# Attention and expert layer on Trainium2: score products on 32-row array tiles, three exponent banks

## The chip, the cores and the metric

The kernel runs on the 8 cores of one Trainium2 chip. Each core handles 2 of 16 batch entries and all of the weights; the cores don't talk to each other. The metric is the time of the slowest core in microseconds of the device.

## The reference

`x` is 16 x 512 x 128 (batch, tokens, channels). Two layers follow each other, each with a residual connection:

```
n = layernorm(x)
Q, K, V = lora_linear(n)        # x W^T + b + x A^T B^T / 8, each 512 x 128, 16 heads of 8
scores  = Q K^T / sqrt(8) + 0.5**head * (key position - query position)
a       = softmax(scores) V
x       = x + n + rezero * lora_linear(a)
m = layernorm(x)
gates   = softmax(m gate_w + gate_b), the two largest of 8 experts kept
x       = x + sum over experts e: gate[e] * (relu(m w1[e] + b1[e]) w2[e] + b2[e])
```

All of it is float32. A head is 8 wide and a row of scores 512 long, so for each batch entry there are 16 x 512 x 512 scores.

## The kernel before

**Stacks.** The score products take `float32r` operands, which keep fewer bits than float32, so Q and K are each split in a high and a low part, and a product over 128 rows adds high x high, high x low and low x high at once. `Qst` and `Kst` hold for each group of 4 heads (`J = 4`, 4 groups a batch entry, 8 groups a core) 128 rows by 512 tokens: 3 parts of 32 rows (4 heads x 8), and 32 rows of constants (`CONST_AT`): 8 for each head, which carry the position term and, in `MAX_ROW` and the row after it, minus the row's maximum, high and low. The first group is made by a projection with stacked weights; for the others whole projections (`project_whole`) are split on ScalarE (`split_hi`) and GpSimd (`split_lo`), and SyncE places the parts in the stacks with 6 DMAs a group (`place_group`).

**One head out of four.** A product over the stack would add up the four heads. So `own` holds for each head a copy of the K stack in which `head_mask` has made the other heads' rows zero: 4 copies of 128 x 512 for each group, in a ring of 4 groups. They are built in `build_own`, on VectorE and ScalarE for group 0, on ScalarE for groups 1 and 2 (`ACT_OWN`), on GpSimd for groups 3 to 7 (L377).

**Slots.** A step is one group and 128 tokens; there are 32 steps. Each has two passes. In the maximum pass `score` (L520) makes 4 products of 128 queries x 512 keys, one for each head in PSUM banks 0 to 3, and VectorE takes the maxima of two banks in one instruction (`take_max`, L845). After four steps the maxima are transposed on TensorE (`max0`, ...), negated and split (L729 on ScalarE, L849 on VectorE) and put in the stack of Q by two DMAs of SyncE (L332). `LAG = 6` slots later the exponent pass begins: `score_t` (L536) makes the transposed scores, 128 keys x 512 queries, with the maximum already taken off; ScalarE takes the exponential (`exp_tile`, L737) into `probs`, and one slot later `weigh` (L552) multiplies the values into one context bank, four heads on four 32-column tiles of the array. A column of ones in the values gives the sums. The order of TensorE in a slot t (step t of the maximum pass, w = t - 6 of the exponent pass) is

```
score_t 0 | score 0, score 1 | max transpose (every 4th slot) | score 2 | score_t 1 |
score 3 | score_t 2 | weigh(w - 1) | score_t 3 | small products of the slot
```

Transposed scores use banks 4 and 5 in turn; from tile `LATE_B` (slot 32, when the maximum pass is over) on, banks 0 to 3. Bank 6 is the context, bank 7 holds all small products (`SMALL`), one after the other: transposes, value projection, output projection, gate logits. Each engine works its queue strictly in the order that is written; a wait on a semaphore holds up all behind it. So slots 0 to 5 have only the maximum pass, slots 6 to 31 both, slots 32 to 38 only the exponent pass and, in 36 and 37, the first two experts' hidden layers of batch entry 0. `copy_ctx` on ScalarE (L745) takes a full context bank to SBUF at the start of slots 15, 23, 31 and after slot 38.

**Experts.** After the slots 16 experts (8 for each batch entry) follow: hidden layer with three `float32r` products for each half (L578 to L580), ReLU on ScalarE (L800), second layer in float32 (L652), weighted sum on VectorE (L923). The hidden halves lie in the ring of `probs` (`H_RING`).

Of the kernel before, what the change touches and what calls it, by code (L numbers as in the profile page):

```python
# [27 lines left out]
P = 128  # L28
# [26 lines left out]
CONST_AT = PARTS * PART_ROWS  # L55
MAX_ROW = CONST_AT + 2
K_RING = 4
# [4 lines left out]
B_BANK, B_RING = 4, 2  # L62
CTX_BANK, SMALL_BANK = 6, 7
LATE_B = J * (STEPS - LAG)
# [3 lines left out]
ACT_OWN = 2  # L68
PROBS_RING = 2
# [33 lines left out]

def head(g, j):
    return J * g + j
# [14 lines left out]
def layer(nc, d, out):  # L120
    with ExitStack() as ctx:
# [7 lines left out]
        small = PS[:, SMALL_BANK, :]  # L129
# [15 lines left out]
        head_mask = sb("head_mask", [P, J])  # L145
# [15 lines left out]
        own = sb("own", [P, K_RING, J, S], F32R)  # L161
# [62 lines left out]
        mask_in, own_built_act, own_built = sem("mask_in"), sem("own_built_act"), sem("own_built")  # L224
# [17 lines left out]
        def whole_bank(m):  # L242
            return PS[:, (CTX_BANK, B_BANK, B_BANK + 1, CTX_BANK)[m], :]

        def own_k(k, j):

            return own[:, k % K_RING, j, :]

        def group_built(eng, k):


            if k == 0:
                eng.wait_ge(built_dve, 4)
            else:

                if k <= ACT_OWN:
                    eng.wait_ge(own_built_act, 2 + J * k)
                else:
                    eng.wait_ge(own_built, J * (k - ACT_OWN))
                eng.wait_ge(q_placed[k], 16 * PARTS)  # L260
# [15 lines left out]
        def hidden_bank(m):  # L276
            return PS[:, B_BANK + m % B_RING if m < EARLY else m % H_BANKS, :]

        def st_bank(n):

            return PS[:, B_BANK + n % B_RING if n < LATE_B else n % A_BANKS, :]
# [5 lines left out]
        def _(sp):  # L287
# [17 lines left out]
            for b in range(B):  # L305
                from_g = 1 if b == 0 else 0
                for i, stack in enumerate((Qst[b], Kst[b])):
                    sp.dma_start(stack[CONST_AT:, from_g:, :].bitcast(F32),
# [3 lines left out]
            def place_group(k):  # L312
# [3 lines left out]
                for i, (stack, parts) in enumerate(((Kst[b], (whole_hi, whole_lo, whole_hi)), (Qst[b], (whole_hi, whole_hi, whole_lo)))):  # L316
# [7 lines left out]
            for k in range(1, ACT_OWN + 1):  # L324
                place_group(k)

            for k in range(STEPS // QT):
# [3 lines left out]
                for part, row in ((nm_hi[m], MAX_ROW), (nm_lo[m], MAX_ROW + 1)):  # L331
                    sp.dma_start(Qst[b][row:P:D, g, :].bitcast(F32), part[:, :].bitcast(F32))\  # L332
                      .then_inc(negmax_placed[m], 16)
                if k == 0:
                    for later in range(ACT_OWN + 1, G):
                        place_group(later)
# [11 lines left out]
        def _(pool):  # L348
# [17 lines left out]
            def build_own(k):  # L366

                b, g = k // G, k % G
                if k == ACT_OWN + 1:
                    pool.wait_ge(mask_in, 16)  # L370
                    pool.wait_ge(consts_placed, 16 * 2 * B)
                pool.wait_ge(k_placed[k], 16 * PARTS)
                if k >= K_RING:

                    pool.wait_ge(st_ready, J * QT * (k - K_RING + 1))
                for j in range(J):
                    pool.tensor_scalar(own_k(k, j), Kst[b][:, g, :].bitcast(F32), head_mask[:, j:j + 1], None, ALU.mult)\  # L377
                        .then_inc(own_built, 1)

# [27 lines left out]
            for k in range(ACT_OWN + 1, GROUPS):  # L407
                build_own(k)
                if k == G:
                    split_w1()  # L410
                if k == G + 1:
                    for b in range(B):
                        residual(b)
# [3 lines left out]
        def _(pe):  # L417
            def fill(name):
# [7 lines left out]
            def turn(src):  # L426
# [4 lines left out]
            def tokens_times(srcT, w, width):  # L431
# [5 lines left out]
            def pass_small(name):  # L437
                kind, _, rest = name.partition("_")
                b = int(name[-1]) if kind in ("x2", "b2") else int(kind[-1])
                if kind.startswith("xn"):  # L440
# [3 lines left out]
                    last = turn(xn[b])  # L444
                elif kind.startswith("v"):
                    fill(name)
                    last = tokens_times(xnT[b], WT[:, 2, :], P)
# [14 lines left out]
                elif kind.startswith("attn"):  # L462
                    fill(name)
                    last = turn(attn)
                elif kind.startswith("out"):
                    fill(name)
                    pe.wait_ge(weights_ready, 5)
                    last = tokens_times(attnT, WT[:, 3, :], P)
                elif kind == "x2":
                    fill(name)  # L470
                    pe.wait_ge(normalised, B + b + 1)
                    last = turn(xn[b])
# [5 lines left out]
                elif kind == "b2":  # L478

                    fill(name)  # L480
                    last = tokens_times(wT[b], b2[:, :], P)
                else:
                    fill(name)
                    pe.wait_ge(gate_in, 16 * 2)
                    last = tokens_times(xnT[b], gate_w[:, :], E)
                filled(last)

            def project_first(n):

                qk = 1 - n  # L490
                bank = PS[:, B_BANK + n, :]
# [3 lines left out]
            def project_whole(m):  # L495

                b, qk = m // 2, 1 - m % 2
                if m in (1, 2):

                    pe.wait_ge(built_dve, 4)  # L500
# [10 lines left out]
            def score(t, j):  # L511
# [5 lines left out]
                if t == 0 and j == 2:  # L517

                    pe.wait_ge(own_built_act, 2)
                pe.matmul(PS[:, j, :], Qst[b][:, g, q * P:(q + 1) * P], own_k(t // QT, j), start=True, stop=True)\  # L520
                  .then_inc(scores_ready, 1)

            def score_t(w, i):
                b, g, q = slot_of_step(w)
                n = J * w + i
                if n < B_RING:

                    pe.wait_ge(hi_ready, WHOLE)
                elif n < LATE_B:
                    pe.wait_ge(probs_ready, n - B_RING + 1)  # L530
                elif n < LATE_B + A_BANKS:

                    pe.wait_ge(max_taken, 2 * STEPS)
                else:
                    pe.wait_ge(probs_ready, n - A_BANKS + 1)
# [569 lines left out]
```

## Time and profile before

| | us |
|---|---|
| median of 3 runs | 204.4 (204.2 to 204.66) |
| span of the profiled execution, slowest core (core 2) | 201.7 |
| spans of the 8 cores | 197.2 to 201.7 |
| busy, core 2: TensorE / VectorE / ScalarE / GpSimd | 185.6 / 132.0 / 115.0 / 54.3 |
| granted clock, mean of a core | 0.971 to 1.000 |

The profile gives each instruction's start and duration for one execution; its run's time isn't listed apart from the three, so it is read beside their median: 2.7 us lie around the span. Times within a profile count from the first instruction of the core. A busy share says how full an engine is over all stages; the chain of waits says which engine something else waited for. A float32 product appears as two records.

### The profile page before, as it was taken

To read this page: it belongs to the slowest core of one execution; us is meant where nothing else is said; L and a number is where in the kernel's file an instruction comes from. 1 tells how busy PE (TensorE), PEld (TensorE's weight loads), DVE (VectorE), ACT (ScalarE), POOL (GpSimd) and SP (SyncE) were. 2 spreads that over 40 slices of the span, in tenths; PEclk is the share of its full clock that TensorE was granted. 3 is DMA by queue.
4 is the path that set the end of the run, shared out by engine and by line. 5 is a ranking of instruction groups with operands and counts; after the bars stand their busy time and mean duration, and the time that the engine had idled before them with its cause. 6 is when DMAs were issued, how large, how long until landed. Compare 5 with 4: busy or idle time off the path is not lost.

```text
span 201.5 us, 2849 instructions; the slowest of 8 cores (197.2 to 201.7 us)
## 1 busy us (share of the span) xinstructions
PE 184.8 (92%) x1012; PEld 116.9 (58%) x1012; DVE 131.8 (65%) x301; ACT 115.1 (57%) x204; POOL 54.3 (27%) x41
## 2 busy tenths in 40 slices
PE   0389998699999999999999999899999999999992
PEld 0362655344544445454555453345799998988991
DVE  0963489978787687877778875733855869243343
ACT  3141758677667686676856668885344443453320
POOL 8000164283899998438000000000000000000000
PEclk9999999999999999999999999999999999999998
DMA  4879514231203002000000000000000000100001
GB/s 122 189 209 268 123 39 106 52 98 46 61 0 79 2 20 65 0 7 0 3 0 0 8 0 2 3 3 0 2 0 3 0 0 3 52 0 0 5 0 52
DMA packets 8224, 8.18 MB, mean 41 GB/s; under 512 B 1865, under 2 KB 6161, under 8 KB 8082
## 3 DMA queue, kind: packets, MB, share of 16 engines
q1 hardware_dynamic: 7696, 7.40, 14.2%
q10 hardware_dynamic: 514, 0.60, 1.1%
q8 instruction: 8, 0.13, 0.3%
q14 instruction: 6, 0.05, 0.1%
HBM read 3.67 MB, written 0.52 MB: 21 GB/s over the span
## 4 chain that ended last, share of the span: by engine, by line
PE 82%; DVE 7%; DMA 4%; ACT 2%; issue 2%; SPq 1%; DVEq 0%
PE PS L536 16%; PE PS L652 14%; PE PS L552 14%; PE PS L520 13%; PE PS L578 4%; PE PS L580 4%; PE PS L579 4%; DVE rowmax L845 4%; PE PS L433 3%; DMA LB<-in_BT 3%; PE PS L509 2%; PE PS L492 2%; PE PS L428 2%; PE PS L590 1%; ACT probs L737 1%
## 5 line engine op out<-in xcount | busy, mean ns | idle before, releaser
L845 DVE TENSOR_REDUCE rowmax<-PS 128x2 f32<-128x1024 f32 x64 | 76.0, 1219 | 20.2 <-PE PS L520 20.2
L737 ACT ACTIVATE probs<-PS 128x512 f32<-128x512 f32 x128 | 70.9, 596 | 28.9 <-PE PS L536 27.0
L536 PE MATMUL PS<-Qst,own 128*128 128x512 f32 x128 | 50.2, 435 | 1.4 <-ACT probs L737 0.7
L520 PE MATMUL PS<-own,Qst 128*128 128x512 f32 x128 | 44.0, 425 | 1.5 <-DVE rowmax L845 1.3
L536 PEld LDWEIGHTS PS<-Qst,own 128*128 128x128 f32 x128 | 22.0, 188 | 36.0 <-ACT probs L737 31.6
L377 POOL TENSOR_SCALAR own<-Kst,head_mask 128x512 fp32r<-128x512 f32 x20 | 31.0, 1567 | 15.9 <-PE PS L536 11.6
L552 PE MATMUL PS<-probs,V 128*32 128x512 f32 x256 | 34.1, 605 | 0.0
L800 ACT ACTIVATE probs<-PS,b 128x512 f32<-128x512 f32 x28 | 19.2, 688 | 21.3 <-PE PS L580 20.7
L520 PEld LDWEIGHTS PS<-own,Qst 128*128 128x128 f32 x128 | 24.2, 194 | 11.5 <-DVE rowmax L845 4.2
L923 DVE SCALAR_TENSOR_TENSOR x_in<-PS,weight,x_in 128x128 f32<-128x128 f32 x56 | 15.9, 346 | 20.1 <-PE PS L652 19.9
L652 PEld LDWEIGHTS PS<-w,probs 128*128 128x128 f32 x224 | 26.8, 192 | 1.0
L652 PE MATMUL PS<-w,probs 128*128 128x128 f32 x224 | 27.0, 275 | 0.0
L578 PE MATMUL PS<-whole_hi,w_hi 128*128 128x512 f32 x32 | 13.8, 433 | 0.0
L580 PE MATMUL PS<-whole_hi,w_lo 128*128 128x512 f32 x32 | 12.7, 397 | 0.0
L579 PE MATMUL PS<-whole_lo,w_hi 128*128 128x512 f32 x32 | 12.6, 395 | 0.0
L398 POOL TENSOR_TENSOR whole_lo<-full,whole_hi 128x512 fp32r<-128x512 f32 x4 | 5.1, 1274 | 24.2 <-ACT whole_hi L704 24.2
L552 PEld LDWEIGHTS PS<-probs,V 128*32 128x32 f32 x256 | 5.0, 108 | 9.6 <-issue 8.2
L585 PE MATMUL PS<-LB,LA 8*128 8x128 f32 x8 | 2.1, 436 | 8.3 <-DMA LB<-in_BT 8.3
L578 PEld LDWEIGHTS PS<-whole_hi,w_hi 128*128 128x128 f32 x32 | 6.0, 189 | 1.8 <-issue 0.8
L580 PEld LDWEIGHTS PS<-whole_hi,w_lo 128*128 128x128 f32 x32 | 6.0, 188 | 1.4
L585 PEld LDWEIGHTS PS<-LB,LA 8*128 8x128 f32 x8 | 1.8, 323 | 8.3 <-DMA LB<-in_BT 8.3
L579 PEld LDWEIGHTS PS<-whole_lo,w_hi 128*128 128x128 f32 x32 | 6.1, 191 | 0.8
(97 smaller groups left out, 152.5 us busy)
## 6 DMA issues: line engine op xcount, KB each, us to landing
w<-in_w SPq DMA_DIRECT2D x1, 1024.0 KB, 11.1
Kst<-whole_hi SPq DMA_DIRECT2D x14, 64.0 KB, 2.0
Qst<-whole_hi SPq DMA_DIRECT2D x14, 64.0 KB, 2.0
x_in<-in_x SPq DMA_DIRECT2D x2, 256.0 KB, 4.0
full<-in_consts ACTq DMA_DIRECT2D x1, 512.0 KB, 7.9
out<-x_in SPq DMA_DIRECT2D x2, 256.0 KB, 2.3
Kst<-whole_lo SPq DMA_DIRECT2D x7, 64.0 KB, 2.0
Qst<-whole_lo SPq DMA_DIRECT2D x7, 64.0 KB, 2.0
```

Of the source, the lines that this page charges most:

```text
L377: pool.tensor_scalar(own_k(k, j), Kst[b][:, g, :].bitcast(F32), head_mask[:, j:j + 1], None, ALU.mult)\
L520: pe.matmul(PS[:, j, :], Qst[b][:, g, q * P:(q + 1) * P], own_k(t // QT, j), start=True, stop=True)\
L536: pe.matmul(st_bank(n), own_k(w // QT, i)[:, q * P:(q + 1) * P], Qst[b][:, g, :], start=True, stop=True).then_inc(st_ready, 1)
L552: last = pe.matmul(ctx_bank[32 * j:32 * j + 32, :], values[:, at:at + 32], probs[:, w % PROBS_RING, j, :], start=first, stop=last_one)
L578: pe.matmul(bank, w1_hi[:, e, cols], x_hi[b], start=True, stop=False)
L579: pe.matmul(bank, w1_hi[:, e, cols], x_lo[b], start=False, stop=False)
L580: pe.matmul(bank, w1_lo[:, e, cols], x_hi[b], start=False, stop=True).then_inc(hidden_ready, 1)
L652: last = pe.matmul(bank[:, q * C:(q + 1) * C], h(FC * n + c)[:, q * P:(q + 1) * P], w2[:, FC * e + c, :], start=c == 0, stop=c == FC - 1)
L737: act.activation(probs[:, w % PROBS_RING, i, :], st_bank(n), ACT.Exp)\
L800: act.activation(h(m), hidden_bank(m), ACT.Relu, bias=chunk_bias(m)).then_inc(h_ready, 1)
L845: dve.reduce_max(rowmax[k % 2][:, 2 * p:2 * p + 2, q], PS[:, 2 * p:2 * p + 2, :], AX_X).then_inc(max_taken, 1)
L923: last = dve.scalar_tensor_tensor(out=acc[b][:, q, :], in0=PS[:, Y_BANK + n % Y_RING, q * C:(q + 1) * C], scalar=weight[b][:, q, e:e + 1], ...
```

## The change

Rows of the stacks are put in another order: head j has the 32 rows `32 j` to `32 j + 31`, and in them its 8 rows with the three parts and the constants next to each other (`stack_row`). So one head's product reads 32 partitions only, on one 32-row tile of the array, and the masked copies `own`, their builds on three engines, `head_mask` and its DMA are gone. GpSimd now only places V, splits, adds the residual and splits `w1`. Placements write every fourth row of a stack.

In a slot TensorE now goes twice through: two transposed scores, two scores of the maximum pass. On the first side the transposed ones are heads 2 and 3 and the others heads 0 and 1, on the second side the other way round (`B_HEADS`), so four products in a row use the four row tiles and four banks. `weigh`, and in every fourth slot the transpose of the maxima, stand between the sides. The transposed scores and the small products of the slots go round three banks (4, 5 and 7), each one waiting for the reader of the tile three places before it (`ring_free`), until the end of the slots. The first hidden layers use banks 0 to 3. `probs` has three buffers. `copy_ctx` moves one slot ahead, to the end of a slot, and VectorE's `scale_ctx` and `add_out` ahead of the slot's first maximum.

```diff
+KINDS = PARTS + 1
+HEAD_ROWS = KINDS * D
+def stack_row(j, kind, d):
+    return HEAD_ROWS * j + KINDS * d + kind
+MAX_ROWS = (stack_row(0, PARTS, 2), stack_row(0, PARTS, 3))
-B_BANK, B_RING = 4, 2
+RING_BANKS = (4, 5, SMALL_BANK)
+B_HEADS = (2, 3, 0, 1)
-ACT_OWN = 2
-PROBS_RING = 2
+PROBS_RING = 3
...
+def ring_tiles():
+    tiles = []
+    for t in range(LAG, SLOTS):
+        b_step = t - LAG < STEPS
+        names = small_in_slot(t)
+        if b_step:
+            tiles += [J * (t - LAG), J * (t - LAG) + 1]
+        if names and names[0].startswith("max"):
+            tiles.append(names.pop(0))
+        if b_step:
+            tiles += [J * (t - LAG) + 2, J * (t - LAG) + 3]
+        tiles += names
+    return tiles
...
-                          sp.dma_start(stack[PART_ROWS * n:PART_ROWS * (n + 1), g, :].bitcast(F32), part[heads, m, :].bitcast(F32))\
+                        sp.dma_start(stack[n:P:KINDS, g, :].bitcast(F32), part[heads, m, :].bitcast(F32))\
...
-            for k in range(ACT_OWN + 1, GROUPS):
-                build_own(k)
...
+            for b in range(B):
+                residual(b)
+            split_w1()
...
+            def ring_free(tile):
+                n = RING_TILES.index(tile)
+                if n < len(RING_BANKS):
+                    pe.wait_ge(hi_ready, WHOLE)
+                    pe.wait_ge(small_emptied, small_before("max0") + 1)
+                    return
+                held = RING_TILES[n - len(RING_BANKS)]
+                if held in SMALL:
+                    pe.wait_ge(small_emptied, small_before(held) + 1)
+                else:
+                    pe.wait_ge(probs_ready, held + 1)
...
-                if t == 0 and j == 2:
-                    pe.wait_ge(own_built_act, 2)
-                pe.matmul(PS[:, j, :], Qst[b][:, g, q * P:(q + 1) * P], own_k(t // QT, j), start=True, stop=True)\
+                rows = head_rows(j)
+                pe.matmul(PS[:, j, :], Qst[b][rows, g, q * P:(q + 1) * P], Kst[b][rows, g, :], start=True, stop=True)\
                   .then_inc(scores_ready, 1)
...
+                rows = head_rows(B_HEADS[i])
+                ring_free(J * w + i)
+                pe.matmul(st_bank(J * w + i), Kst[b][rows, g, q * P:(q + 1) * P], Qst[b][rows, g, :],
                           start=True, stop=True).then_inc(st_ready, 1)
...
+                for side in range(2):
+                    if b_step:
+                        if w % QT == 0 and side == 0:
+                            k = w // QT
+                            pe.wait_ge(negmax_placed[k % 2], 32 * (k // 2 + 1))
+                        score_t(w, 2 * side)
+                        score_t(w, 2 * side + 1)
+                    if t < STEPS:
+                        if t % QT == 0 and side == 0:
+                            group_built(pe, t // QT)
+                        score(t, 2 * side)
+                        score(t, 2 * side + 1)
+                    if side == 0 and w >= 1:
+                        weigh(w - 1)
+                    if side == 0 and names and names[0].startswith("max"):
+                        pass_small(names.pop(0))
...
-            act.dma_start(head_mask[:, :], d["head_mask"]).then_inc(mask_in, 16)
...
-            build_own(0)
...
-                if t >= 15 and (t - 15) % (2 * QT) == 0:
-                    copy_ctx((t - 15) // (2 * QT))
...
+                if t >= 14 and (t - 14) % (2 * QT) == 0:
+                    copy_ctx((t - 14) // (2 * QT))
```

## Rows read from the trace of the kernel before

**Rows 1.** The page, core 2: busy time of the engines
```profile
PE 185.6 (92%) x1012; PEld 117.2 (58%) x1012; DVE 132.0 (65%) x301; ACT 115.0 (57%) x204; POOL 54.3 (27%) x41
```

**Rows 2.** Chain of waits, core 2, one slot: start us, us, what
```profile
49.69 1.00 PE PS L552 x8
50.69 0.67 PE PS L536 x2
...
52.79 0.99 PE PS L552 x8
```

**Rows 3.** Groups by shape, core 2, 44 to 65 us: busy us, mean ns, idle before
```profile
L845 DVE TENSOR_REDUCE rowmax<-PS 128x2 f32<-128x1024 f32 x14 | 16.7, 1219 | 4.4 <-PE PS L520 4.4
...
L552 PE MATMUL PS<-probs,V 128*32 128x512 f32 x52 | 7.0, 604 | 0.0
...
L536 PEld LDWEIGHTS PS<-Qst,own 128*128 128x128 f32 x28 | 4.7, 187 | 7.8 <-ACT probs L737 7.4
```

**Rows 4.** Timeline, core 2, 61 to 69 us: start us, us, engine, line, operation
```profile
61.69 1.09 ACT L737 ACTIVATE probs<-PS 128x512 f32<-128x512 f32 x2
...
63.06 0.30 PEld L536 LDWEIGHTS PS<-Qst,own 128*128 128x128 f32 x2 [0.84 <-ACT probs L737]
...
63.60 2.27 ACT L737 ACTIVATE probs<-PS 128x512 f32<-128x512 f32 x4 [0.82 <-PE PS L536]
...
67.67 1.79 ACT L737 ACTIVATE probs<-PS 128x512 f32<-128x512 f32 x3
...
68.33 0.50 PE L536 MATMUL PS<-Qst,own 128*128 128x512 f32 x1 [0.24 <-ACT probs L737]
```

**Rows 5.** Chain of waits, core 2, the start
```profile
2.34 0.36 ACTq L671
...
22.84 0.87 PE PS L520 x2
23.73 4.70 DVE rowmax L845 x4
```

**Rows 6.** Timeline, core 2: the first maxima on their way back
```profile
34.87 0.27 DVE L849 SCALAR_TENSOR_TENSOR nm_lo<-PS,nm_hi 16x128 fp32r<-16x128 f32 x1
...
37.77 0.50 PE L536 MATMUL PS<-Qst,own 128*128 128x512 f32 x1 [0.71 <-DMA Qst<-nm_lo]
```

**Rows 7.** Chain, core 2: a slot with a context copy, then one with maxima
```profile
65.24 0.99 PE PS L552 x8
...
68.83 1.00 PE PS L552 x8
...
71.99 1.00 PE PS L552 x8
```

**Rows 8.** Timeline, core 2: `weigh` of slots 31 to 33, and the first expert after slot 38
```profile
121.92 1.06 PE L552 MATMUL PS<-probs,V 128*32 128x512 f32 x8
...
124.16 1.07 PE L552 MATMUL PS<-probs,V 128*32 128x512 f32 x8
...
126.34 1.07 PE L552 MATMUL PS<-probs,V 128*32 128x512 f32 x8
...
142.36 0.50 PE L578 MATMUL PS<-whole_hi,w_hi 128*128 128x512 f32 x1
```

**Rows 9.** Windows, cores 2, then 1: length, busy by engine, granted clock, DMA
```profile
36.00:38.00 2.00, 0.96 (x3) 0.53 (x4) 2.00 (x3) 1.00 (x2) 0.38 (x1) 1.00 0.09 24
38.00:40.00 2.00, 2.00 (x6) 1.42 (x6) 1.55 (x2) 0.75 (x2) 0.00 (x0) 0.59 0.48 118
...
34.00:36.00 2.00, 1.27 (x6) 0.43 (x5) 2.00 (x4) 1.78 (x5) 2.00 (x3) 1.00 0.38 96
36.00:38.00 2.00, 1.38 (x4) 0.50 (x4) 2.00 (x3) 1.90 (x4) 0.65 (x1) 1.00 0.01 4
```

**Rows 10.** Chain, core 2: the same two products early and later
```profile
21.13 1.71 PE PS L509 x2
...
29.20 0.86 PE PS L509 x2
```

More of the change, by code:

```diff
@@ L128, in layer, with small_of @@
         PS = ctx.enter_context(nc.psum_tensor("PS", [P, 8, S], F32))
-        small = PS[:, SMALL_BANK, :]
+        def small_of(name):
+            return PS[:, ring_bank(name) if name in RING_TILES else SMALL_BANK, :]
         ctx_bank = PS[:, CTX_BANK, :]
@@ L330, in _ @@
                 sp.wait_ge(small_emptied, small_before(f"max{k}") + 1)
-                for part, row in ((nm_hi[m], MAX_ROW), (nm_lo[m], MAX_ROW + 1)):
-                    sp.dma_start(Qst[b][row:P:D, g, :].bitcast(F32), part[:, :].bitcast(F32))\
+                for part, row in zip((nm_hi[m], nm_lo[m]), MAX_ROWS):
+                    sp.dma_start(Qst[b][row:P:HEAD_ROWS, g, :].bitcast(F32), part[:, :].bitcast(F32))\
                       .then_inc(negmax_placed[m], 16)
                 if k == 0:
-                    for later in range(ACT_OWN + 1, G):
-                        place_group(later)
+                    place_group(G - 1)
                 if k + G < GROUPS:
@@ L424, in filled, with turn @@
                 ins.then_inc(small_filled, 1)
-            def turn(src):
+            def turn(small, src):
                 for q in range(QT):
@@ L429, in turn, with tokens_times @@
                 return last
-            def tokens_times(srcT, w, width):
+            def tokens_times(small, srcT, w, width):
                 for q in range(QT):
@@ L439, in pass_small @@
                 b = int(name[-1]) if kind in ("x2", "b2") else int(kind[-1])
+                small = small_of(name)
+                if name in RING_TILES:
+                    ring_free(name)
                 if kind.startswith("xn"):
@@ L443, in pass_small @@
                     pe.wait_ge(normalised, b + 1)
-                    last = turn(xn[b])
+                    last = turn(small, xn[b])
                 elif kind.startswith("v"):
                     fill(name)
-                    last = tokens_times(xnT[b], WT[:, 2, :], P)
+                    last = tokens_times(small, xnT[b], WT[:, 2, :], P)
                 elif kind.startswith("max"):
@@ L463, in pass_small @@
                     fill(name)
-                    last = turn(attn)
+                    last = turn(small, attn)
                 elif kind.startswith("out"):
@@ L467, in pass_small @@
                     pe.wait_ge(weights_ready, 5)
-                    last = tokens_times(attnT, WT[:, 3, :], P)
+                    last = tokens_times(small, attnT, WT[:, 3, :], P)
                 elif kind == "x2":
@@ L471, in pass_small @@
                     pe.wait_ge(normalised, B + b + 1)
-                    last = turn(xn[b])
+                    last = turn(small, xn[b])
                 elif kind.startswith("wT"):
@@ L480, in pass_small @@
                     fill(name)
-                    last = tokens_times(wT[b], b2[:, :], P)
+                    last = tokens_times(small, wT[b], b2[:, :], P)
                 else:
@@ L484, in pass_small @@
                     pe.wait_ge(gate_in, 16 * 2)
-                    last = tokens_times(xnT[b], gate_w[:, :], E)
+                    last = tokens_times(small, xnT[b], gate_w[:, :], E)
                 filled(last)
@@ L848, in negmax_rest @@
                 dve.wait_ge(negmax_hi, k + 1)
-                dve.scalar_tensor_tensor(out=nm_lo[k % 2][:, :], in0=small[0:J * QT, 0:P], scalar=-1.0,
+                dve.scalar_tensor_tensor(out=nm_lo[k % 2][:, :], in0=small_of(f"max{k}")[0:J * QT, 0:P], scalar=-1.0,
                                          in1=nm_hi[k % 2][:, :].bitcast(F32), op0=ALU.mult, op1=ALU.subtract)\
@@ L864, in add_out @@
                 dve.wait_ge(x1_ready, b + 1)
-                dve.tensor_tensor(X1[b][:, :, :], small.rearrange("p (q c) -> p q c", q=QT), X1[b][:, :, :], ALU.add)\
+                dve.tensor_tensor(X1[b][:, :, :], small_of(f"out{b}").rearrange("p (q c) -> p q c", q=QT), X1[b][:, :, :], ALU.add)\
                    .then_inc(small_emptied, 1)
@@ L1089 @@
     arrays["b2"] = ffn("b2")
-    for name in ("ident", "slopes", "consts", "head_mask"):
+    for name in ("ident", "slopes", "consts"):
         arrays[name] = const[name]
```

160 lines of the change are left out of this document (42 added, 118 removed).

## The prediction

> **What bounds the kernel now.** I read the page first, for the balance over the span [rows 1]: TensorE is busy 92%, VectorE 65%, ScalarE 57%, and the shares are those of two parts, attention (23.73 us [rows 5] to 142.36 [rows 8]) and experts after it; the change is in the first. Then the chain of waits, for the pitch of a slot [rows 2]: in the middle of attention one group of values' products (`weigh`, L552) starts 3.10 us after the other, and everything between the two is TensorE. Then the groups by shape in a steady stretch, for what a slot costs each engine [rows 3]: VectorE 2 x 1.219 = 2.44 us (two maxima over two banks), ScalarE 4 exponentials, TensorE 8 score products and 8 records of `weigh`. Last the timeline of one slot, for the latencies between engines [rows 4].
>
> In rows 2, `weigh` holds TensorE 1.00 us. Eight score products follow. They fill the other 2.10 us: the first two take 0.67 [rows 2], and the six after them (2.10 - 0.67) / 6 = 0.24 each. So 8 x 0.24 = 1.92, plus 1.00, plus 0.18 for the turns into and out of `weigh`, is 3.10. So TensorE bounds slots 6 to 31 (both passes), and VectorE idles 4.4 us in 21 there [rows 3]. Before slot 6 only the maxima run, four of them in 4.70 us [rows 5]: VectorE bounds. In slots 32 to 38 only the exponentials run.
>
> **The change, part by part.** I write T0 to T3 for the transposed scores of the exponent pass, A0 to A3 for the scores of the maximum pass, E0 to E3 for the exponentials, W for `weigh`.
>
> *Score products on 32-row tiles.* Every product now reads 32 partitions, and the four of one side (T, T, A, A) lie on four different row tiles and in four banks. No row of before shows row tiles. The nearest is W itself: four fp32 products on four 32-column tiles; its 8 records show 0.604 us each [rows 3] and take 1.00 us together [rows 2], so column tiles do run side by side. Bounds for a side of four: 4 x 0.24 = 0.96 if row tiles don't overlap; one pitch, 0.24, if they overlap wholly. The weights of each are still 128 columns; two loads in a row take 0.30 us where one takes 0.19 [rows 3, 4], so 0.11 each. I take 4 x 0.11 = 0.44 per side, the loads being the part I see no reason to overlap. TensorE then needs 2 x 0.44 + 1.00 + 0.18 = 2.06 us a slot and is no longer what bounds it.
>
> The Trainium skill (TensorE: Matmul & The Clock Gate, LDWEIGHTS) says that a 32x128 weight load takes as long as a 128x128 one, because the columns count; that speaks against a full fourfold gain, and the pitch of 0.11 is what I used. The same page (Part 3, measured speedup) gives 3.07x for four row tiles, which would make a side 0.96 / 3.07 = 0.31 us, an estimate. With either the slot below comes out the same.
>
> *Three exponent banks, and W between the halves.* What sets the slot then is a ring through ScalarE. TensorE's order is T0 T1 A0 A1 W T2 T3 A2 A3, and W weighs the slot before, so it waits for that slot's E3; T2 stands behind W. So: T2 to the start of E2 0.54 us (63.06 to 63.60 [rows 4]); E2 and E3 1.09 (the x2 row of 61.69 [rows 4]); E3's end to TensorE 0.06 (an exponential ends at 67.67 + 1.79 / 3 = 68.27, the product that waits for it starts at 68.33 [rows 4]); W 1.00. Sum 2.69. A wait of a mode change or of A0, A1 in front of W isn't in it, and I take 2.75 (bounds 2.65 and 2.9). E0 and E1 (1.1 us) fit into the 1.54 us of W and T2's latency; A0, A1 and A2, A3 are each issued when their banks have long been read, and VectorE's 2.44 fits in 2.75. With three banks T0 needs the E1 and T1 the E2 of the slot before, neither of them late. 26 slots x (2.75 - 3.10) = **-9.1 us**.
>
> *Maxima's transpose and small tiles in the ring.* In every fourth slot the transpose of the maxima stands between W and T2, so in the ring of 2.69; before, such a slot took 3.16 where the others took 3.10 [rows 7]. Bounds 0 and 0.3 (the transpose with its own turn); I take 0.2, six times: **+1.2 us**. Copying a context bank cost 0.49 us a time (3.59 for 3.10 [rows 7]), since the next W waits for it; it still does, three times: 0. The small tiles of slots 25 to 29 now take a bank out of three, and T1 then needs E3 instead of E2, A0, A1 and W stand behind it: 0.2 to 0.3 for four of them, **+1.0 us** (bounds 0 and 2).
>
> *The maxima on their way back.* From the end of VectorE's L849 (34.87 + 0.27) to the first T of the group it takes 37.77 - 35.14 = 2.63 us [rows 6]. Two slots of 2.75 leave about 2.6 of it covered: 0 to 0.3 us late a group, and T0 has over a half microsecond before E0 wants it. 0. The placements keep their number (6 DMAs a group) and their order on SyncE's queue, only their rows interleave; nothing queues behind them until the next maxima. 0.
>
> *What goes.* 20 products on GpSimd, 10 on ScalarE and 2 on VectorE that build `own`: none on the chain, except that the first scores wait; there TensorE is busy with L509 until 22.84 anyway [rows 5]. The mask's DMA stood in front of the constants' (0.36 us on ScalarE's queue [rows 5]): 0 to 0.36 off the start, I take 0.3. The first pair of scores took 0.89 us to the first maximum [rows 5], at the slower pace of that stretch; side by side it may save 0.2 to 0.7. Together **-0.8 us**. Slots 0 to 5 stay VectorE's.
>
> *Tail.* Before, from the W of slot 31 to the experts 142.36 - 121.92 = 20.44 us, with two slots of 2.24 and 2.18, when four banks served T [rows 8]. Now these are 2.75 each (+1.1), which eats into the waits of the slots behind them (for the maxima's DMA and for the normalised x). After that 3.0 to 3.1 a slot where hidden layers stand in it. I get 3 x 2.75 + 3.0 + 2.9 + 3.1 + 2.8 + 1.0 = 21.1: **+0.7 us**. The experts (201.7 - 142.4 = 59.3 us) are unchanged: TensorE bounds them.
>
> *Clock.* In core 2 the granted clock was 0.59 in the 2 us after a stretch where TensorE was busy 0.96 of 2 us [rows 9]. With the pairs of slots 4 and 5 side by side TensorE is idle more there, so more cores will show this dip: **+0.5 us** (0 to 1.3).
>
> Sum: -9.1 + 1.2 + 1.0 - 0.8 + 0.7 + 0.5 = -6.5. The profiled span is 201.7 us, and the median of the runs 204.4, so 2.7 lie around the span; 195.2 + 2.7 = **197.9 us**, and its own range, from the bounds above, is 194.5 to 201.5.
>
> **Rivals.**
> 1. *VectorE bounds the slot.* If the ring is shorter than I count, the slot is 2.44 + 0.27 / 4 (one L849 in four slots [rows 6]) = 2.51 us: 26 x (2.51 - 3.10) = -15.3 in place of -9.1 + 1.2, so 190.5 us. For it: VectorE is the next busiest [rows 1]. Against it: 0.54, 1.09 and 1.00 are measured and follow each other by the program's waits. The Trainium skill (TensorEngine Tiling, PSUM Bottleneck) says just this, that tiling speeds up the products and leaves the reading of PSUM as the bound.
> 2. *Row tiles don't overlap.* TensorE's work stays 3.10 us a slot, and the ring of 2.69 hides under it: only -0.8, +0.7 and some of the ring's small tiles are left, 204.3 us, give or take 1. For it: no row shows overlap of row tiles. Against it: column tiles overlap.
> 3. *The granted clock halves in the slots themselves* (the rival that ends slower). At half pace (the start, whose products all come at it) two L509 took 1.71 for 0.86 us [rows 10], so W takes 2.0, the latency 0.75: 0.75 + 1.09 + 0.06 + 2.0 = 3.9 us a slot; over all 26 slots +20.8 instead of -9.1, so 228 us. Each such slot costs 1.15 over my forecast, so it decides from about six slots at half clock on. For it: the dip of rows 9 follows an idle TensorE, and nothing in the trace shows such short products with waits between them. Against it: TensorE is to be busy by its records some 2.3 of 2.75 us, and in core 1 a stretch with 1.27 of 2 was followed by 1.00 [rows 9]. The Trainium skill (the page on the clock gate, Part 1) has it that the low clock is the default and activity releases it.
>
> **How the numbers follow.** Forecast 0.54, VectorE 0.13, no overlap 0.13, clock for six slots or more 0.14, something else between 200 and 204 (partial overlap, more late waits) 0.06. A change within 0.2% (0.4 us) is about what a measurement can't tell. No overlap splits into 0.04 faster, 0.05 same and 0.04 slower, the last case into 0.03, 0.01 and 0.02. Faster: 0.54 + 0.13 + 0.04 + 0.03 = 0.74; same: 0.05 + 0.01 = 0.06; slower: 0.14 + 0.04 + 0.02 = 0.20. The range from 191.5 to 205 us leaves out most of the clock's case and the lower part of VectorE's.
>
> **What the profile after would show.** Score products of one side starting within about 0.35 us of each other (if 0.24 apart: rival 2). W to W 2.75 us, with TensorE waiting for ScalarE ahead of W, and T2 right behind W. VectorE idle 0.3 us a slot (if not: rival 1). Granted clock 1.00 from 44 us on (if 0.5: rival 3). From the last W to the experts' end as before. I am wrong if the side's products drain one by one, if W waits for A0, A1 and these for VectorE, or if the clock falls.

## The result, and the profile after

The changed kernel takes 229.42 us (median of 4 runs, 227.55 to 230.12) where the kernel before takes 204.51: 1.119 times the time, 95% interval 1.1145 to 1.1236. I had forecast 197.9 and a range up to 205. The time is near that of rival 3 (228 us), to which I had given 0.14. Ratios here and below leave out executions in which the cores of one die were disturbed.

The page of the slowest core (core 0), busy time and two rows of its 40 slices (tenths of the slice; PEclk is the granted clock of TensorE in tenths), against [rows 1]:

```profile
PE 200.4 (89%) x1012; PEld 101.3 (45%) x1012; DVE 132.7 (59%) x299; ACT 107.1 (47%) x194; POOL 23.2 (10%) x21
...
PE   0098997899999999999999998899999999999993
...
PEclk9999999555555555555555999967699999999999
```

The last of these rows before (core 2):

```profile
PEclk9999999889999999999999999999999999999999
```

TensorE is still "busy" nine tenths of the time, and from the 8th to the 22nd slice it runs at half its clock. The spans of the cores, which were 197.2 to 201.7 us before, now differ by 34 us, and go with the clock:

```profile
core 0: 225.7 us, clock 0.788
...
core 3: 216.7 us, clock 0.835
...
core 5: 191.6 us, clock 0.973
...
core 7: 210.8 us, clock 0.846
```

Core 5 is the one that got its clock back soon. It is the nearest to the kernel that I had forecast: 191.6 + 2.7 = 194.3, though for one core with an early start (its first maximum comes at 21.2 us, that of core 2 before at 23.7). Its chain of waits over one slot, from one `weigh` (now L566) to the next (L550 is `score_t`, L543 `score`), against [rows 2]:

```profile
69.09 1.05 PE PS L566 x8
70.14 0.47 PE PS L550 x2
70.60 0.59 ACT probs L728
71.20 0.04 issue
71.24 0.49 PE PS L550
71.74 0.01 PE PS L543
71.75 0.60 PE PS L566
```

This is 2.66 us, and it goes through ScalarE: W, T2 to E2, one exponential, and a product that waits for it. That product is the T1 of the next slot, which needs the bank that E2 has read; W starts 0.5 us behind it. My ring went another way, through E3 to W. The row L543 adds only 0.01 us behind L550: these products run side by side. The timeline of the same core shows a whole side (x2 is two products):

```profile
61.12 0.18 PEld L550 LDWEIGHTS PS<-Qst,Kst 32*128 32x128 f32 x2 [0.84 <-ACT probs L728]
61.13 0.50 PE L550 MATMUL PS<-Qst,Kst 32*128 32x512 f32 x2
61.13 0.18 PEld L543 LDWEIGHTS PS<-Kst,Qst 32*128 32x128 f32 x2
61.13 0.50 PE L543 MATMUL PS<-Kst,Qst 32*128 32x512 f32 x2
```

All four products and their weight loads start within 0.01 us. The loads overlap too, which I had doubted: two loads took 0.30 us before [rows 4], here 0.18.

The same slot in core 0, at half clock, against the 2.66 above:

```profile
69.73 1.86 PE PS L566 x8
71.59 0.77 PE PS L550 x2
72.36 0.59 ACT probs L728
72.95 0.04 issue
73.00 0.79 PE PS L550
73.79 0.01 PE PS L543
```

4.06 us: `weigh` 1.86 for 1.05, the latency 0.77 for 0.47. Where the clock is lost and found shows in the windows (length, busy us of TensorE, its weight loads, VectorE, ScalarE, GpSimd; then the granted clock); first core 0, then core 5:

```profile
36.00:40.00 4.00, 2.11 (x10) 0.91 (x9) 4.00 (x6) 1.53 (x3) 3.83 (x4) 0.91 0.26 68
40.00:44.00 4.00, 3.38 (x14) 1.50 (x14) 3.80 (x4) 2.15 (x5) 3.84 (x5) 0.50 0.28 72
44.00:48.00 4.00, 3.75 (x19) 1.16 (x16) 2.75 (x3) 2.01 (x5) 3.92 (x2) 0.50 0.37 98
```

```profile
32.00:36.00 4.00, 2.11 (x9) 0.97 (x9) 4.00 (x6) 0.29 (x1) 3.92 (x4) 0.86 0.13 36
36.00:40.00 4.00, 3.85 (x20) 1.14 (x19) 3.44 (x3) 2.76 (x6) 3.84 (x4) 0.50 0.37 105
...
44.00:48.00 4.00, 3.77 (x26) 1.21 (x22) 2.65 (x3) 2.34 (x6) 0.39 (x1) 0.86 0.07 19
48.00:52.00 4.00, 3.11 (x24) 0.99 (x27) 3.62 (x4) 3.41 (x7) 0.00 (x0) 1.00 0.29 83
```

Both fall in the window where VectorE is full (4.00) and TensorE busy 2.11 of 4 us: slots 4 and 5, the stretch I had named. By 40 us all eight cores are at 0.50. Cores 0, 2, 4 and 6 stay there until 119 to 125 us, cores 1, 3 and 7 until 88 to 100, core 5 until 45. Whoever is back at 1.00 stays there until the tail, where five cores (0 to 4) lose it once more, between 132 and 150 us.

Distances from one W to the next, in us, ten of them from slot 9 on. In every group of four, two distances are longer for the transpose of a maximum and the wait for it (one of them before); the one of 3.58, 3.24 or 4.42 holds a context copy:

```
before, core 2         3.10 3.10 3.15 3.10 3.10 3.58 3.17 3.10 3.11 3.10
after, core 5 (1.00)   2.67 2.66 2.81 2.87 2.66 3.24 2.82 2.88 2.66 2.66
after, core 0 (0.50)   4.07 4.07 4.28 4.38 4.06 4.42 4.28 4.38 4.06 4.07
```

The account of core 0 (225.7) against core 2 of before (201.7): first W 44.20 against 43.35 us, +0.9 (its first maximum came 3.4 us later, and the stretch up to W is 2.5 us shorter); from there to the W of slot 31 96.4 against 78.6, +17.8; to the last W 24.8 against 19.4, +5.4; the experts behind it 60.3 and 60.3. That is the 24.0 us.

### The profile page after: what moved, and what is told of

Its sections match the earlier page's. It is cut to its first block, busy times and chain, and to the rows that moved or that the text cites. A ratio compares the mean times of both kernels' runs of the same rounds, so it can differ in the third digit from the quotient of the medians.

```text
span 225.7 us, 2813 instructions; the slowest of 8 cores (191.6 to 225.7 us)
## 1 busy us (share of the span) xinstructions
PE 200.4 (89%) x1012; PEld 101.3 (45%) x1012; DVE 132.7 (59%) x299; ACT 107.1 (47%) x194; POOL 23.2 (10%) x21
## 4 chain that ended last, share of the span: by engine, by line
PE 82%; ACT 6%; DMA 5%; DVE 3%; issue 1%; SPq 1%; DVEq 0%; ACTq 0%
PE PS L566 22%; PE PS L550 20%; PE PS L656 13%; ACT probs L728 5%; PE PS L587 4%; DMA LB<-in_BT 4%; PE PS L588 3%; PE PS L589 3%; PE PS L455 3%; DVE rowmax L832 3%; PE PS L534 2%; PE PS L450 2%; PE PS L517 2%; PE PS L543 2%; PE PS L599 1%
## 5 line engine op out<-in xcount | busy, mean ns | idle before, releaser
L832 DVE TENSOR_REDUCE rowmax<-PS 128x2 f32<-128x1024 f32 x64 | 77.5, 1224 | 30.2 <-PE PS L543 30.0
L728 ACT ACTIVATE probs<-PS 128x512 f32<-128x512 f32 x128 | 67.3, 599 | 45.9 <-PE PS L550 45.7
L550 PE MATMUL PS<-Qst,Kst 32*128 32x512 f32 x128 | 57.7, 673 | 5.8 <-ACT probs L728 4.7
L566 PE MATMUL PS<-probs,V 128*32 128x512 f32 x256 | 52.4, 904 | 1.1 <-ACT full L736 1.1
L550 PEld LDWEIGHTS PS<-Qst,Kst 32*128 32x128 f32 x128 | 22.7, 255 | 61.1 <-issue 29.6
L543 PE MATMUL PS<-Kst,Qst 32*128 32x512 f32 x128 | 43.5, 691 | 1.7 <-DVE rowmax L832 1.6
L787 ACT ACTIVATE probs<-PS,b 128x512 f32<-128x512 f32 x28 | 19.2, 688 | 21.3 <-PE PS L589 20.7
L910 DVE SCALAR_TENSOR_TENSOR x_in<-PS,weight,x_in 128x128 f32<-128x128 f32 x56 | 15.8, 344 | 20.2 <-PE PS L656 20.1
L543 PEld LDWEIGHTS PS<-Kst,Qst 32*128 32x128 f32 x128 | 16.0, 249 | 7.3 <-DVE rowmax L832 4.4
L566 PEld LDWEIGHTS PS<-probs,V 128*32 128x32 f32 x256 | 6.0, 129 | 13.4 <-ACT probs L728 11.5
L805 DVE BATCH_NORM_STATS2 stats<-x_in 128x6 f32<-128x128 f32 x8 | 1.7, 281 | 9.3 <-DMA x_in<-in_x 9.3
L720 ACT ACTIVATE nm_hi<-PS 16x128 fp32r<-16x128 f32 x8 | 2.1, 267 | 10.2 <-PE PS L478 10.2
L836 DVE SCALAR_TENSOR_TENSOR nm_lo<-PS,nm_hi 16x128 fp32r<-16x128 f32 x8 | 2.2, 277 | 7.9 <-ACT nm_hi L720 7.9
```

The costliest lines, as they stand in the source:

```text
L543: pe.matmul(PS[:, j, :], Qst[b][rows, g, q * P:(q + 1) * P], Kst[b][rows, g, :], start=True, stop=True)\
L550: pe.matmul(st_bank(J * w + i), Kst[b][rows, g, q * P:(q + 1) * P], Qst[b][rows, g, :], start=True, stop=True).then_inc(st_ready, 1)
L566: last = pe.matmul(ctx_bank[32 * j:32 * j + 32, :], values[:, at:at + 32], probs[:, w % PROBS_RING, j, :], start=first, stop=last_one)
L728: act.activation(probs[:, w % PROBS_RING, B_HEADS[i], :], st_bank(n), ACT.Exp)\
L787: act.activation(h(m), hidden_bank(m), ACT.Relu, bias=chunk_bias(m)).then_inc(h_ready, 1)
L832: dve.reduce_max(rowmax[k % 2][:, 2 * p:2 * p + 2, q], PS[:, 2 * p:2 * p + 2, :], AX_X).then_inc(max_taken, 1)
```

## The experiments

All are made of the changed kernel. Unused products go into PSUM banks that nobody needs at that time and are overwritten; they change no result. "Before" was run beside each.

### Holding the clock through slots 4 and 5

```diff
+def filler(bank, n, rows=P):
+    for _ in range(n):
+        pe.matmul(PS[:, bank, :], Kst[0][0:rows, 0, 0:P], Kst[0][0:rows, 0, :], start=True, stop=True)
...
                         score(t, 2 * side + 1)
+                    if t == 3:
+                        filler(RING_BANKS[0], 1)
+                    if 4 <= t <= 6 or (t == 7 and side == 0):
+                        pe.wait_ge(hi_ready, WHOLE)
+                        filler(CTX_BANK, {4: 3, 5: 3 + 3 * side, 6: 2, 7: 3}[t])
```

> The changed kernel with 26 unused float32r products of 128 rows x 512 columns in slots 3 to 7, placed where TensorE would wait for VectorE there (into banks that are free until slot 6 or 7). Nothing else differs. All 8 cores of the changed kernel showed a granted clock falling to 0.50 between 32 and 40 us, just when TensorE was busy 2.1 of 4 us. Theory A (the fall is set off by that thin stretch, and a core at full clock keeps it, as core 5 did from 48 us on): every core stays at 1.00 through the slots, the slot is 2.8 us, spans 189 to 194, time 192 to 197. Rival B (the slots themselves can't hold the clock; core 5 was luck): the clock falls some time after slot 8, spans 210 to 225, time 220 to 230.

The edit adds 24 products, not 26. Core 1 in the stretch that had been thin:

```profile
32.00:36.00 4.00, 3.96 (x16) 2.09 (x16) 2.89 (x4) 0.27 (x1) 3.85 (x4) 1.00 0.03 8
```

Measured: 206.7 us (203.3 to 211.1 over 6 runs), ratio 1.012 (1.002 to 1.022). In the profiled run all eight cores are at 1.00 from 32 to 120 us. In core 2 the slots take 2.66 to 2.88 us, those with a context copy 3.24, those with small tiles 3.09 to 3.30. So Theory A's first half holds: the slots keep the clock once they have it. But the time is 10 us above its forecast. Seven cores lost the clock in the tail (between 120 and 136 us); in core 7 those slots took 4.05, 4.55 and 3.91 us, where core 2, which kept it, took 2.66, 3.09 and 3.09. I had not covered that stretch. And the filling isn't free where it stands: from a core's first maximum to its first W it is 20.3 to 21.2 us here, and 16.6 to 17.1 in six cores of the changed kernel (18.5 and 19.3 in the two others).

### One burst after the fall

```diff
+                if t == LAG + 1:
+                    pe.wait_ge(max_taken, 2 * t + 1)
+                    filler(0, 24)
```

> The changed kernel with 24 unused 128-row products in a row, once, at the end of slot 7 (into bank 0): some 6 to 10 us of dense work, after the fall. Theory A (both clocks keep themselves in these slots): the burst brings every core to 1.00 and it stays there to the tail, slot 2.7 to 2.8, time 198 to 206 in spite of the burst's 6 to 10 us. Rival B: the clock falls again within 20 us, time above 220.

Measured: 206.06 us (3 runs, 204.8 to 211.9; no interval), at the upper end of what Theory A gave. Core 0 around the burst:

```profile
40.00:44.00 4.00, 4.00 (x12) 3.20 (x13) 1.23 (x1) 1.07 (x2) 3.81 (x1) 0.66 0.22 59
44.00:48.00 4.00, 4.00 (x25) 2.41 (x23) 0.53 (x1) 0.63 (x2) 0.00 (x0) 1.00 0.00 0
48.00:52.00 4.00, 3.79 (x26) 1.20 (x22) 3.52 (x5) 3.11 (x7) 0.00 (x0) 1.00 0.08 20
```

In the profiled run every core is back at 1.00 by 52 us and stays so for some 75 us; core 0 pays 9.98 us for the burst's slot and then has 2.87, 2.66, 2.66. So what was missing was not something each slot needs: both clocks keep themselves in these slots. The tail takes the clock from four cores again (0, 1, 2 and 4).

### Two unused products in every slot, of 128 or of 32 rows

```diff
+                if LAG <= t < 36:
+                    pe.wait_ge(max_taken, 2 * min(t, STEPS - 1) + 1 + (t >= STEPS))
+                    filler(0, 2, 128)        # the other kernel: filler(0, 2, 32)
```

> The changed kernel with two unused products of 128 rows x 512 columns at the end of each slot from 6 to 35, into bank 0 after its maximum is taken, where TensorE would wait for ScalarE. The thin stretch of slots 4 and 5 is untouched, so the clock should fall at 32 to 40 us as before. If more work in the waits brings it back, it returns within some 10 us: slot 2.8 to 3.1, time 197 to 207. If not: slot 4.1 to 4.9 at 0.50, time 230 or more.

> The same as the run with two 128-row products per slot, but the two read 32 rows (one row tile, one after the other, so they last as long). Theory 1 (how many rows work matters): the clock stays at 0.50 for tens of us as in the changed kernel, time 225 to 235, whatever the other run does. Rival 2 (only the time TensorE has nothing in flight matters): it goes as the run with 128 rows, within 3 us.

Measured: with 128 rows 200.2 us (2 runs), ratio 0.982 (0.976 to 0.988); with 32 rows 210.9 us (2 runs, 209.6 and 212.2). With 128 rows every core is back by 44 to 52 us and keeps the clock through slots and tail. With 32 rows the cores are back by 48, 52, 56, 56, 56, 60, 64 and 96 us, and one (core 4) loses the clock again in the tail. Neither of my two forecasts for the 32-row kernel holds: it is neither without effect nor the same. Core 0 of the 32-row kernel and core 0 of the 128-row kernel, 60 to 80 us:

```profile
60.00:80.00 20.00, 19.73 (x91) 6.61 (x86) 12.49 (x12) 11.11 (x22) 0.00 (x0) 0.50 0.10 25
```

```profile
60.00:80.00 20.00, 19.44 (x132) 7.02 (x128) 17.25 (x17) 16.14 (x32) 0.00 (x0) 1.00 0.14 38
```

The busy share is 0.99 at half clock and 0.97 at full clock. It does not tell the two apart.

### The rows of the products: 128, 64, and 32 on one tile

Three kernels, each with the line below changed. In the first two the scores are sums over heads, and a second edit scales the exponential's input by 1e-6; in the third all four heads are head 0. The 128-row kernel without the scaling gave no time, as its values aren't finite.

```diff
         def head_rows(j):
-            return slice(HEAD_ROWS * j, HEAD_ROWS * (j + 1))
+            return slice(0, P)                                             # 128 rows
+            return slice(2 * HEAD_ROWS * (j // 2), 2 * HEAD_ROWS * (j // 2 + 1))  # 64 rows
+            return slice(0, HEAD_ROWS)                                     # 32 rows, one tile
```

> The changed kernel with every score product over all 128 rows of the stack (scores are sums over four heads) and the exponential's input scaled by 1e-6 so that it stays finite; the output is not the reference's. Order, banks and waits are those of the change. Theory 1 (the 32-row products, side by side, are what keeps the clock low): products 0.24 us apart, slot about 3.1 us, the clock back at 1.00 within some 4 us of its fall as in the kernel before, time 202 to 207. Rival 2 (the order with the values' product between the halves, and the three banks, cost the clock): 0.50 for tens of us, time 225 or more.

> The changed kernel with each product over 64 rows (its head and a neighbour; sums over two heads, exponential's input scaled by 1e-6, output not the reference's). Two products can run side by side instead of four. If the clock's return depends on the rows at work: between the 128-row run (back in about 4 us) and the 32-row kernel (40 to 90 us): back in 5 to 30 us, time 200 to 215. If only 128 rows help: 225 or more.

> The changed kernel with all four heads' products on the first 32 rows (head 0 four times; the output is not the reference's): still 32-row products, but on one row tile, so they can't run side by side. If it is the number of rows at work that keeps the clock low: 0.50 for tens of us, slot 5 us or more there, time 240 or more. If it is the time with nothing in flight: the clock returns within some 10 us of its fall, slot 3.1, time 203 to 210.

Measured: 128 rows 203.87 us, ratio 0.9994 (0.9965 to 1.0024); 64 rows 203.9, ratio 0.995 (0.991 to 0.999); 32 rows on one tile 292.6 us, ratio 1.43. Core 4 of the first, core 0 of the second, core 0 of the third:

```profile
32.00:36.00 4.00, 3.44 (x9) 2.43 (x10) 2.88 (x3) 1.29 (x3) 3.84 (x4) 0.67 0.29 74
36.00:40.00 4.00, 4.00 (x20) 2.23 (x18) 2.95 (x3) 2.60 (x6) 3.92 (x3) 0.90 0.35 93
40.00:44.00 4.00, 4.00 (x22) 2.05 (x20) 3.46 (x4) 3.20 (x8) 2.95 (x1) 1.00 0.14 38
```

```profile
36.00:40.00 4.00, 3.88 (x12) 2.41 (x14) 3.52 (x4) 2.06 (x4) 3.84 (x4) 0.50 0.31 82
40.00:44.00 4.00, 3.78 (x18) 0.98 (x16) 2.63 (x3) 1.80 (x5) 3.92 (x3) 0.65 0.31 78
44.00:48.00 4.00, 3.99 (x24) 1.60 (x28) 3.50 (x5) 3.10 (x8) 2.72 (x1) 1.00 0.16 45
```

```profile
60.00:80.00 20.00, 20.00 (x62) 9.30 (x61) 9.71 (x9) 8.07 (x16) 0.00 (x0) 0.50 0.08 22
```

With 128 rows the clock falls on four cores and is back by 40 us; the four others show no fall. That is as in the kernel before (four cores, back by 44). With 64 rows all eight fall and are back by 44 to 52; with 32 rows side by side after 45 to 125. With 32 rows one after the other `weigh` stays at half pace (1.94 us) through slots 7 to 36 on all eight cores, although TensorE is in a product 20.00 of 20 us. The new order and the three banks with 128-row products cost nothing (0.9994) and bring nothing: there the slot is 3.08. So it is the narrow products that keep a fallen clock down, and neither the order nor the waiting. The scaling makes all of `weigh`'s exponentials nearly 1 in the first two kernels; no run has it with 32 rows, so its share is not shown, but the 128-row filling above brought the clock back with the true values.

With 64 rows the slot at full clock is 2.84 and 3.05 us, and the sides show pairs side by side.

### The one-tile kernel with the clock held

> All products on the first 32 rows (head 0 four times; output not the reference's), plus the 26 unused 128-row products of slots 3 to 7 that keep the clock up into the slots. Without them this kernel stayed at 0.50 for all slots although TensorE never waited. If either clock keeps itself here too: 1.00 through the slots, slot 3.1 to 3.2, time 203 to 215. If this mix of 32-row products can't hold the clock at all: it falls within 20 us after slot 7 and stays, time 265 to 295.

The edit is the one-tile line together with the filling of slots 3 to 7. Measured: 304.9 us (4 runs; no interval), above both ranges, and by its clock the slowest core is in the second case. But the cores part: 0, 1, 3 and 4 fall between 40 and 48 us and stay down, spans 286.8 to 302.0; cores 5, 6 and 7 hold 1.00 until 136 to 139 us, with slots of 3.07 us, spans 211.8 to 214.5. Core 5:

```profile
60.00:80.00 20.00, 19.89 (x104) 9.85 (x103) 15.15 (x15) 14.41 (x30) 0.00 (x0) 1.00 0.12 32
```

One program, the same products, nearly no waits in either, and both clocks last for 90 us or more. That is the sharpest form of what core 5 and core 0 of the changed kernel show. Core 2 (237.5 us) adds a return: its products ran at half pace until the three filling products of slot 7 (L556), and from the second `weigh` (L571) on at full pace, until the tail:

```profile
62.60 1.65 PE L556 MATMUL PS<-Kst 128*128 128x512 f32 x3
64.18 1.79 PE L571 MATMUL PS<-probs,V 128*32 128x512 f32 x8
...
67.97 1.06 PE L571 MATMUL PS<-probs,V 128*32 128x512 f32 x8
```

### Both fillings, and a longer warm-up

> The two kinds of filling together: 26 unused products in slots 3 to 7 and two in each slot from 6 to 35, all of 128 rows. The clock should stay at 1.00 from 20 us to the end on nearly every core: spans 189 to 193, time 192 to 196, 4 to 6% under the kernel before. If the time is 198 or more, the fillings cost on the path what they give.

> The kernel with both fillings (slots 3 to 7, and two products a slot) and twice the float32 warm-up products at the start (6 for 3). In the run with both fillings the spread of the cores (192 to 199 us) came from the start alone: on the slow cores the first projections (two records of 1.0 us each for 0.55) ran at the slower pace. If the longer warm-up bridges the wait for the normalised x, the slow cores lose 3 us and the fast ones gain at most 1.5: slowest span 195 to 197, time 197 to 199.5, against 201.4 of the run before. If it only delays the front: 202 to 204.

The edits are those above put together; the second also has `WARM` 6 for 3. Measured: 201.4 us, ratio 0.977 (0.971 to 0.983), and 199.4 us, ratio 0.979 (0.975 to 0.982). Both beat the kernel before and the changed one. The second lies in its forecast. The first missed its own (192 to 196) by 5 us: slots and tail are at 1.00 on all cores, spans 192.2 to 199.1, and the 7 us between the cores lie ahead of the first maximum (19.9 us in core 2, 26.9 in core 7). What its expectation had named for such a time is there too: from the first maximum to the first W it is 20.7 to 21.1 us, some 4 more than in most cores of the changed kernel. The kernel with the two products a slot alone (0.982) pays 17.8 to 20.2 there, and its ratio doesn't differ from these two: no gain from filling slots 3 to 7 as well is shown. With six warm-up products the profiled spans are 192.4 to 196.7; the ratios of the two don't differ, so that this is worth anything is not shown. One slot of core 2 of the first (L556 is the filling, L571 `weigh`):

```profile
57.50 1.04 PE PS L571 x8
58.54 0.43 PE PS L550 x2
58.97 0.01 PE PS L543 x2
58.98 0.66 PE PS L556 x2
59.65 0.50 PE PS L550 x2
60.14 0.01 PE PS L543
60.16 1.05 PE PS L571 x8
```

2.66 us, as without filling: the two products lie in TensorE's wait for ScalarE. They use it up: the chain of this slot has no row of ScalarE any more.

### The order inside a slot

Both fillings, but the order of the kernel before (T0 A0 A1 max A2 T1 A3 T2 W T3), with one and with two filling products a slot. `B_HEADS` is (3, 0, 1, 2), and the list of the ring follows the order.

```diff
-                for side in range(2):
...
+                score_t(w, 0)
+                for j in (0, 1):
+                    score(t, j)
...
+                score(t, 2)
+                score_t(w, 1)
+                score(t, 3)
+                score_t(w, 2)
+                weigh(w - 1)
+                score_t(w, 3)
```

> 32-row tiles, three banks and fillings in slots 3 to 7 as before, but the order inside a slot is that of the kernel before (T0 A0 A1 max A2 T1 A3 T2 W T3), and one unused 128-row product a slot instead of two. Here only T3 stands behind W, so the ring T3, E3, W is 0.54 + 0.56 + 0.06 + 1.00 = 2.2 us and VectorE (2.44 and 0.28 every fourth slot) bounds the slot: 2.5 to 2.6 us against the 2.75 to 2.8 of the order of the change. Time 188 to 196 if the clock holds. Rival: the order makes no difference, 2.8 a slot, time 196 to 202.

> The same with two unused products a slot: if one a slot is too little to hold the clock, this one is faster; if the clock holds in both, this one is the same or up to 3 us slower, since the second product (0.24 us) delays T0 in slots of 2.5 us.

Measured: 206.85 us, ratio 1.005 (0.9996 to 1.011), and 212.3 us, ratio 1.035 (1.028 to 1.042); neither forecast of the first holds, nor that of the second (up to 3 us more). Core 4 of the first had slots of 3.46, 2.60, 2.70, 2.60 us in turn: the plain slot is near what I had forecast, barely shorter than 2.66, and every fourth is 0.65 longer than in the change's order. The first slots with small tiles take 3.69 to 3.94 where the change's order has 3.10 to 3.31. From its first to its last W it is 94.6 us, against 91.2 in core 2 of the kernel with both fillings. Of the waits of that core between 50 and 100 us, this one belongs to the maxima (total us, times, longest):

```profile
PEld PS L550 <- DVE nm_lo L860: 4.2, 5, 0.8
```

The maxima's transpose has the bank that T3 needs three places later, and here T3 stands right behind W, before VectorE has read the bank. The order of the change is thus the better one for a ring that small tiles share. The second filling product costs 5 us: with the first, TensorE's chain is full.

## Why the prediction was wrong, point by point

- **The step that failed is the clock's term**, "+0.5 us (0 to 1.3)". It measured +24 us net on the slowest core (225.7 against 201.7), with the gain of the slots taken off; with my other terms (-7.0) the clock alone is some +31, an estimate. I had read [rows 9] as a dip of two to four microseconds, since that is how long it lasts in the kernel before; I took the length of the dip for a property of the chip. It goes with the products that follow the fall: 3 to 4 us with 128 rows, 7 to 14 with 64, 10 to 85 with 32. The fall itself I had placed rightly. I even gave the price (3.9 us a slot at half clock; 4.06 and 4.28 measured) and the point from which it decides (six slots), and then put 0.14 on it because TensorE would be busy 2.3 of 2.75 us. The busy share is no evidence on this, as two of the windows above show.
- **Score products side by side**: right, and better than taken. A side starts within 0.01 to 0.35 us, weight loads included, where I had 0.44. It changes nothing, since the slot isn't TensorE's any more. The Trainium skill (TensorE: Matmul & The Clock Gate, Part 3) has row tiles start some 4 ns apart; the trace agrees within its hundredth of a microsecond.
- **The ring through ScalarE**: the size is right (2.69 by the rows of before, 2.66 and 2.67 measured where the clock is full), the path only in part. I had W wait for E3 and called the wait of T1 for E2 "not late"; the chain shows that very wait, and then 0.5 us until W starts. At full clock the two paths happen to be equally long: 1.05 + 0.47 + two exponentials of 0.55 + 0.04 is 2.66 too. That is luck. At half clock they part: mine would be 1.86 + 0.77 + 1.10 + 0.04 = 3.77 by the rows of core 0, where 4.06 was measured.
- **Maxima in the ring**: +0.2 a group taken; the slot is 2.81 to 2.85 and the one behind it 2.87, so +0.36 a group. I had not seen the second: T0 of the next slot waits for the bank until VectorE's L836 has read it (in core 5 at 67.8 us it stands in the chain).
- **Context copy**: 0.49 taken as before, 0.57 measured. **Small tiles**: the six distances from the W of slot 25 to that of slot 31 (one with a context copy) sum to 18.7 us in core 5 against 21.4 before, -2.7, and six plain ones give -2.6: nothing where I had put +1.0.
- **Start**: from the first maximum to the first W it is 16.6 to 17.1 us in six cores (18.5 and 19.3 in two), where before it was 18.7 to 20.5. I had called these slots unchanged. No run tests what gave this.
- **Tail**: from the W of slot 31 to the last one 20.9 us in core 5 against 19.4 before, +1.4 for my +0.7. In most cores the clock fell there too.
- **Sum without the clock**: core 2 of the run with both fillings takes 91.2 us from first to last W, core 4 of before, like it a core with a short start, 97.9: -6.8 (-7.4 with core 2 of the first experiment, whose slots hold no filling from slot 8 on: 90.5). My terms for this stretch, -9.1 + 1.2 + 1.0 + 0.7, make -6.2, in part because the maxima, too small, and the small tiles, too large, cancel. At full clock the forecast of 197.9 stands beside 199.4 to 201.4 measured, in kernels that carry fillings.
- **Rivals**: VectorE as the bound and no overlap are excluded by the slots (2.66 us, in which VectorE idles 0.28). Rival 3 came true in its mechanism; that its 228 us is so near 229.4 is in part luck. It put all 26 slots at half clock (+20.8). In core 0 some 20 are (+17.8 up to slot 31), and the loss in the tail (+5.4), of which rival 3 says nothing, makes up for the rest.

What stays open: why eight cores that had all fallen came back at such different times in one execution. In cores 0, 2, 4 and 6 the return falls within 5 us of the first 128-row transposes of slot 25 (116.0 to 123.3 us), which fits the runs with 128-row filling but was not tested alone. Why the one-tile kernel kept the clock in some cores and not in others is open too.

## What to carry to other kernels

A change that makes TensorE's work thinner must be priced at both clocks: first ask whether the new stretch would get the clock back if it started at half. If it would not, look for the stretch ahead of it in which TensorE idles, and fill that one and the tail with wide products. Look at what they cost: in slots that waited for ScalarE two of them cost 0.6 us in 91 (91.2 against 90.5), but ahead of the slots 24 of them cost some 4 us, and in an order without waits one more a slot cost 5. And judge by the granted clock and the duration of like instructions, never by the busy share.

## What the runs showed of the hardware

- **Both clocks keep themselves.** The same slots ran at 0.50 for 80 us in one core and at 1.00 for 80 us in another of one execution (cores 0 and 5 of the changed kernel); a burst of 24 wide products turned the one into the other. The Trainium skill (TensorE: Matmul & The Clock Gate, Part 1) says that the low clock is the default and that activity releases it; the runs agree, and add that what these records call busy is not enough: 20.00 of 20 us with 32-row products left it at 0.50.
- **A granted clock of 1.00 can be an empty record.** In core 2 of the one-tile kernel the column says 1.00 all the time, and `weigh` takes 1.94 us in nearly all slots, as at half clock, in a span of 288.2:

```profile
102.68 1.94 PE L566 MATMUL PS<-probs,V 128*32 128x512 f32 x8
```

```profile
100.00:108.00 8.00, 8.00 (x23) 4.37 (x22) 3.76 (x4) 3.93 (x9) 0.00 (x0) 1.00 0.01 3
```

  The start of the kernel before is such a case: [rows 10] show the same two products at 1.71 and 0.86 us, and I had half seen it. So is the start of core 2 in the one-tile kernel with filling.
- **A turn of the array costs about 0.2 us.** In the slot with filling, the first wide product starts 0.43 us after the narrow ones begin, and the next narrow ones 0.43 after the second wide one, where two wide ones are 0.23 apart. The Trainium skill (TensorEngine Tiling (Array Packing), Key Properties) says that a change of tiling mode drains TensorE; the 0.2 us fit that.
